# A two-direction state-space layer with mixture-of-experts gating: another way to pick the two experts, other hand-written orders, and another table set named ahead of softplus

## The chip, the cores and the metric

One Trainium2 chip, all 8 cores, each with 4 of the 32 clips and no traffic between them. The metric is the time on the device of the slowest core, in microseconds, as a median over runs.

## The reference, cut to what matters

Everything is float32. `x` is 32 clips of 750 frames of 64 channels, and three stages make 375 tokens of each clip.

1. Tokens: a depthwise convolution of 5 taps and stride 2, a normalization over the clip, a parametric ReLU. The result is `h`.
2. Mamba in two directions on the layer-normalized `h`. For each direction: `x` and `z` by matrix products, a causal convolution of 4 taps, SiLU, then `delta = softplus(dt @ dt_w.T + dt_b)`, `B` and `C`, and the recurrence over tokens for 128 channels with 16 states each: `s = exp(delta * A) * s + delta * x * B`, `y = sum over states of s * C`. Then `y + x * D`, times `silu(z)`, times the output matrix; the mean of both directions is added to `h`.
3. Mixture of experts on the layer-normalized `h`:

```python
logits = xf @ gate_w + gate_b          # 8 experts
probs = softmax(logits)
top2_vals, top2_idx = top_k(probs, 2)  # weight of all other experts: 0
for e in range(8):                     # hidden 128, exact GELU
    acc += cw[:, e, None] * (gelu(xf @ W1[e] + b1[e]) @ W2[e] + b2[e])
h = h + acc
```

## The kernel before, in words

A core has 4 clips and 2 directions, so 8 *units* (unit 2c is clip c forward, 2c+1 backward). The 128 channels x 16 states of a unit are cut into 4 *steps* of 32 channels x 16 states: 4 states x 32 channels lie on the partitions, 4 more states in the free dimension (4 x 375 tokens). This gives 32 steps, numbered 0 to 31.

One step goes through all engines:

- TensorE replicates `delta * x` over the partitions into `ps_du` (`replicate_du`, L653). It does so for step s+1 at the top of its list for step s, after it has waited until the drive of step s-1 is made.
- VectorE (`scan`, L987) multiplies this by B in two halves (L1001, the *drive*, into `ps_b`) and runs the recurrence in two halves (L1015, into `states`, 6 slots). Ahead of the recurrence of step s it waits for the decays, and from step 6 on for the job `sum` of unit (s-6)//4, which frees the slot.
- ScalarE makes the decays `exp(delta * A)` four steps ahead (`decays`, L813; for steps 0 to 3 by the jobs `spread`, L749), into 5 slots.
- GpSimd multiplies the states by C (`weight_states`, L1070).
- TensorE sums them over the states with the job `sum` of a unit (17 matrix products, L662), which waits for GpSimd to have weighted all four steps of the unit.

`delta` and B, C get onto the right partitions by way of DRAM: SP writes them out and reads them back replicated (`write_delta`, `read_delta`, `write_bc`, `read_bc`, L443 to L466), in the order of the list `DMAS` (L176), with waits inside, so that an entry holds all that stand behind it. SP also carries the gate weights of clips 0 to 2 this way (`write_weights`, `read_weights`).

All other work is cut into *jobs*, TensorE products into one of three PSUM banks that are used in turn (`BANKS`, `banks_of`, L196): `x`, `z`, `dt`, `bc`, `cen`, `var` make the inputs of a unit, `sum` and `out` finish it, `ecen`, `evar`, `logit`, `hid`, `trans`, `exp`, `base` are the experts' part. A job can start only when the job three places before it has been taken out of its bank by ScalarE or VectorE. From the marker `late` on there are seven banks. The order of the jobs on each engine is written out by hand: `BEFORE` (L67) holds what comes ahead of step 0, `BESIDE` (L81) what each engine does beside each step; on VectorE the key is (step, point): points 0 and 1 follow the two halves of the drive, points 2 and 3 the two halves of the recurrence, and (32, 0) is behind the last one. VectorE's own jobs are `gate` (times silu(z), L1020), `un`, `eun`, `prod` and `gather` (sum over experts), and the gating.

ScalarE holds one table set at a time. `table(name)` (L691) loads a set by hand when it differs from the last one so loaded: `SILU` for `x` and `z`, `SOFTPLUS` for `dt`, `GELU` for `hid`, `NATURAL` for all exponentials and logarithms. The job `dt` (L740) calls `table(SOFTPLUS)` and then `take`, which issues the ACTIVATE at L700.

Gating of a clip (`gating_op`, L932) is 17 small VectorE instructions on 125 x 24 elements (3 tokens x 8 experts on each partition): bias, maximum, subtraction, then equality against the maximum times `rank` (8 to 1, so that of equal values the first expert wins), a maximum of that, equality again, the same once more for the second expert, the sum of both choices; then, when ScalarE has made the exponentials (`exps`), their sum, reciprocal, and two products. Each waits for the one before it. Those of clips 0 and 1 are strewn one by one between the halves of the steps (`GATING_AT`, L183; `between`, L977), those of clips 2 and 3 come in one go behind the last step.

Of the kernel before, what the change touches and what calls it, by code (L numbers as in the profile page):

```python
# [23 lines left out]
P = 128  # L24
# [4 lines left out]
T = TOKENS  # L29
# [19 lines left out]
NATURAL, SILU, GELU, SOFTPLUS = "natural_log_exp_and_others", "silu_and_others", "gelu_and_others", "softplus_and_others"  # L49
# [3 lines left out]
for _name, _n in (("tok_w", TAPS), ("tok_b", 1), ("gamma", 1), ("beta", 1), ("alpha", 1), ("conv_b", 2), ("dt_b", 2),  # L53
# [9 lines left out]
    "gate_w": [P, EXPERTS], "gate_b": [CT, CHUNKS, EXPERTS], "rank": [CT, EXPERTS],  # L63
# [4 lines left out]
    'pe': [('warm', 15), ('warm', 14), ('warm', 10), ('warm', 9), ('warm', 8), ('warm', 2), ('warm', 7), ('warm', 12),  # L68
        ('warm', 6), ('warm', 1), ('warm', 13), ('mean', 0), ('warm', 0), ('warm', 5), ('warm', 4), ('warm', 11),
        ('warm', 16), ('wdt',), ('mean', 1), ('gvar', 0), ('warm', 3), ('gvar', 1), ('cen', 0), ('cen', 1),  # L70
        ('var', 0), ('var', 1), ('x', 0), ('x', 1), ('x', 2), ('z', 3), ('dt', 1), ('dt', 0), ('brep', 1),
        ('brep', 3), ('bc', 1), ('brep', 2), ('brep', 0), ('spread', 0), ('du', 0), ('bc', 0), ('spread', 1),
        ('du', 1)],
    'act': [('conv', 0), ('conv', 1), ('gvar', 0), ('wdt',), ('gvar', 1), ('half wo',), ('cen', 0), ('cen', 1),
        ('var', 0), ('var', 1), ('x', 1), ('x', 0), ('x', 2), ('z', 3), ('dt', 1), ('dt', 0), ('bc', 1),
        ('spread', 0), ('bc', 0), ('spread', 1), ('spread', 2), ('bc', 2)],
    'pool': [],
    'dve': [('conv', 0), ('conv', 1), ('mean', 0), ('mean', 1), ('prelu', 0), ('un', 0), ('un', 1), ('prelu', 1),
        ('brep', 1), ('brep', 3), ('du', 0), ('du', 1), ('brep', 2), ('brep', 0)],
# [3 lines left out]
        0: [('spread', 2), ('bc', 2)],  # L83
        2: [('spread', 3), ('x', 3), ('dt', 2), ('bc', 3)],
# [1025 lines left out]
```

## Time and profile before

| | us |
|---|---|
| median of 3 runs | 255.67 (255.65 to 256.72) |
| the profiled execution | 258.61 |
| its span on core 0, the slowest | 256.8 |
| spans of the 8 cores | 251.6 to 256.8 |
| busy, PE / DVE / ACT / POOL | 203.2 / 201.4 / 177.3 / 120.4 |
| granted clock of TensorE, core 0 | 0.814 of full speed |

Times in the trace count from the start of the span. A row of the timeline gives start, duration of the merged instructions, engine, line, operation, output <- inputs, their count, and in brackets the idle time ahead of them with what ended it. "issue" in the chain of waits is time in which an engine waited for nothing that the profile shows. VectorE's rows overlap by nearly 0.1 us each, so that the cost of an instruction is read from the start of the next.

### The profile page before, as it was taken

How to read it: one execution, taken by the hardware profiler on the slowest of the kernel's cores; microseconds unless marked ns; L12 is line 12 of the kernel's file. 1: busy time of each engine (PE TensorE's matmuls, PEld its weight loads, DVE VectorE, ACT ScalarE, POOL GpSimd, SP SyncE). 2: the span in 40 equal slices, each digit the busy share in tenths (PEclk: the TensorE clock that was granted, in tenths of full speed). 3: DMA queues.
4: the chain of work that ended last, by engine and by line, in shares of the span. 5: the costliest groups of instructions: out<-in, count | busy, mean ns of one | idle time of the engine just before them, and what ended most of it. 6: DMA issues, size and time to landing. Idle time of an engine off the chain costs nothing.

```text
span 256.8 us, 2814 instructions; the slowest of 8 cores (251.6 to 256.8 us)
## 1 busy us (share of the span) xinstructions
PE 203.2 (79%) x810; PEld 97.0 (38%) x810; DVE 201.4 (78%) x274; ACT 177.3 (69%) x295; POOL 120.4 (47%) x52
## 2 busy tenths in 40 slices
PE   0968897566964998985799686729879789999995
PEld 0943333222322434321344331412323444365744
DVE  0862259998889998999969998999899999507232
ACT  2227769998996897998752799993665373387731
POOL 0300000599646776578556576677555596300000
PEclk9977988866885788886578868685889999999798
DMA  6910045936196565292679139408900320060000
GB/s 134 251 57 0 0 126 126 208 73 161 56 201 134 120 119 127 52 210 62 143 171 205 25 81 204 117 2 165 188 6 4 74 47 4 2 142 8 10 7 15
DMA packets 19003, 24.63 MB, mean 96 GB/s; under 512 B 2560, under 2 KB 18348, under 8 KB 18988
## 3 DMA queue, kind: packets, MB, share of 16 engines
q1 hardware_dynamic: 18700, 24.29, 44.2%
q10 hardware_dynamic: 288, 0.16, 0.3%
q8 instruction: 7, 0.11, 0.2%
q14 instruction: 8, 0.07, 0.1%
HBM read 22.30 MB, written 2.15 MB: 95 GB/s over the span
## 4 chain that ended last, share of the span: by engine, by line
PE 37%; ACT 20%; DVE 17%; issue 12%; DMA 10%; POOL 1%; SPq 1%; DVEq 0%; ACTq 0%; POOLq 0%
PE ps_job L514 26%; DVE states L1015 10%; PE ps_du L514 9%; ACT dec L822 8%; ACT L694 5%; DMA drep<-delta_scratch 4%; DVE ps_b L1001 3%; DMA spread_w<-bc_scratch 3%; PE ps_b L514 3%; DMA x_or_prod<-in_x 2%; DVE h L850 2%; ACT L700 2%; POOL states L1076 1%; DMA delta_scratch<-delta 1%; ACT delta L700 1%
## 5 line engine op out<-in xcount | busy, mean ns | idle before, releaser
L1076 POOL TENSOR_TENSOR states<-states,bcrep 128x1500 f32<-128x1500 f32 (+1 forms) x32 | 106.0, 3318 | 87.0 <-DVE states L1015 85.1
L1015 DVE TENSOR_TENSOR_SCAN states<-dec,ps_b 128x750 f32<-128x750 f32 x64 | 107.1, 1701 | 0.0
L822 ACT ACTIVATE dec<-drep,decay 128x374 f32<-128x374 f32 x112 | 57.9, 594 | 9.0 <-DVE states L1015 6.7
L1001 DVE TENSOR_TENSOR ps_b<-ps_du,bcrep 128x750 f32<-128x750 f32 x64 | 57.9, 933 | 4.7 <-PE ps_du L514 4.6
L694 ACT ACT_TABLE_LOAD x36 | 46.2, 1283 | 1.3 <-PEq L1099 0.7
L514 PE MATMUL ps_du<-du,w_sel_d 128*128 128x375 f32 x64 | 34.0, 629 | 5.8 <-DVE ps_b L1001 3.1
L514 PE MATMUL ps_job<-states,w_sum_n 128*32 128x375 f32 x224 | 24.4, 588 | 5.0 <-POOL states L1076 5.0
L514 PE MATMUL ps_job<-eun,w_w 128*128 128x375 f32 x50 | 22.5, 559 | 1.5 <-DVE x_or_prod L914 1.5
L514 PEld LDWEIGHTS ps_du<-du,w_sel_d 128*128 128x128 f32 x64 | 14.0, 240 | 22.7 <-issue 18.7
L700 ACT ACTIVATE hidden<-ps_job,w_cols 128x375 f32<-128x375 f32 x25 | 13.9, 575 | 12.0 <-PE ps_job L514 11.7
L514 PE MATMUL ps_job<-xs,w_wbc 128*32 128x375 f32 x48 | 11.8, 580 | 6.6 <-issue 5.0
L514 PE MATMUL ps_job<-un,w_conv_rep 128*128 128x375 f32 x32 | 13.6, 572 | 2.3 <-ACT delta L700 1.5
L514 PEld LDWEIGHTS ps_job<-states,w_sum_n 128*32 128x32 f32 x224 | 7.5, 126 | 20.4 <-issue 13.9
L514 PEld LDWEIGHTS ps_job<-eun,w_w 128*128 128x128 f32 x50 | 9.6, 211 | 11.0 <-issue 5.3
L514 PE MATMUL ps_job<-h,w_twin 128*64 128x377 f32 (+1 forms) x22 | 8.7, 751 | 6.2 <-ACT bc L700 2.2
L514 PE MATMUL ps_job<-un,w_wz 128*128 128x375 f32 x16 | 8.4, 626 | 6.3 <-issue 5.7
L514 PE MATMUL ps_b<-w_average 128*128 128x128 f32 x34 | 7.3, 395 | 6.6 <-DMA w_average<-in_average 6.6
L514 PE MATMUL ps_job<-sq,w_average 128*128 128x377 f32 (+1 forms) x14 | 8.3, 700 | 3.3 <-ACT cen L700 3.3
L850 DVE SCALAR_TENSOR_TENSOR h<-x_or_prod,w_cols,h 128x375 f32<-128x375 f32 x8 | 5.6, 696 | 6.1 <-ACT h L715 5.9
L514 PE MATMUL ps_job<-hidden,w_w 128*64 128x375 f32 x48 | 10.3, 524 | 0.0
L514 PEld LDWEIGHTS ps_job<-un,w_conv_rep 128*128 128x128 f32 x32 | 6.9, 223 | 8.9 <-issue 5.5
L1059 POOL TENSOR_TENSOR x_or_prod<-x_or_prod 128x750 f32<-128x750 f32 (+1 forms) x4 | 5.0, 1246 | 10.1 <-DVE x_or_prod L914 10.0
(146 smaller groups left out, 246.2 us busy)
## 6 DMA issues: line engine op xcount, KB each, us to landing
bcrep<-bc_scratch SPq DMA_DIRECT2D x28, 375.0 KB, 7.7
drep<-delta_scratch SPq DMA_DIRECT2D x28, 187.5 KB, 4.1
spread_w<-bc_scratch SPq DMA_DIRECT2D x6, 375.0 KB, 6.3
delta_scratch<-delta SPq DMA_DIRECT2D x7, 187.5 KB, 2.0
x_or_prod<-in_x SPq DMA_DIRECT2D x2, 375.0 KB, 5.6
bcrep<-bc_scratch SPq DMA_DIRECT2D x4, 187.5 KB, 3.9
w_w<-in_w SPq DMA_DIRECT2D x1, 512.0 KB, 5.5
bc_scratch<-bc SPq DMA_DIRECT2D x8, 46.9 KB, 2.7
```

The lines of the kernel that those rows point to most:

```text
L514: return pe.matmul(*args, skip_group_check=True, **kw)
L694: act.preload_act_table_set(name)
L700: act.activation(to, bank(job)[0:rows, 0:columns], func, **kw).then_inc(taken(job), 1)
L822: ins = act.activation(dec[:, step % DEC_SLOTS, k * T + 1:k * T + T], drep[:, n % 2, g, seg(r)], ACT.Exp, scale=decay[:, 1, at:at + 1])
L850: v.scalar_tensor_tensor(h[:, n], x[:, n, parity, at:at + T], col("tok_w", tap), h[:, n], ALU.mult, ALU.add).then_inc(tap_added[n], 1)
L1001: v.tensor_tensor(ps_b[:, part].rearrange("p (a b) -> p a b", b=T), ps_du[:, step % 2, 0:T].unsqueeze(1).to_broadcast([P, NG // 2, T]), bc ...
L1015: v.tensor_tensor_scan(states[:, step % ST_SLOTS].rearrange(flat)[:, part][:, order], dec[:, step % DEC_SLOTS, r + i * half:r + i * half + ...
L1059: g.tensor_tensor(prod[:, 0:half], prod[:, 0:half], prod[:, half:2 * half], ALU.add).then_inc(gathered, 1)
L1076: g.tensor_tensor(states[:, step % ST_SLOTS, part], states[:, step % ST_SLOTS, part], bcrep[:, n % 2, 1, part], ALU.mult)\
```

## The change

The table set loaded ahead of softplus has another name:

```diff
-NATURAL, SILU, GELU, SOFTPLUS = "natural_log_exp_and_others", "silu_and_others", "gelu_and_others", "softplus_and_others"
+NATURAL, SILU, GELU, SOFTPLUS = "natural_log_exp_and_others", "silu_and_others", "gelu_and_others", "softplus"
```

The gating of a clip becomes 13 calls: bias; `max`, which gives the 8 logits of a token in descending order (one call for each of the 3 tokens of a partition); subtraction of the first of them; a copy of the first two into `two_best`, whose other six places hold 3e38; `match_replace`, which puts -3e38 where a logit is the first match of one of the eight (3 calls); then sum, reciprocal, product with "was replaced", product with the reciprocal. `rank`, its load and its copy go. Only the operations in `GATING_NEEDS` wait for an earlier one.

```diff
-                    act.wait_ge(gating, GATING_OPS * n + 2)
-                    act.activation(probs[:], logits[:], ACT.Exp).then_inc(exps_ready, 1)
+                    act.wait_ge(gating, GATING_OPS * n + 4)
+                    act.activation(probs[:], probs[:], ACT.Exp).then_inc(exps_ready, 1)
...
-                elif i > 1:
-                    v.wait_ge(gating, GATING_OPS * c + i - 1)
+                elif i in GATING_NEEDS:
+                    v.wait_ge(gating, GATING_OPS * c + GATING_NEEDS[i])
...
-                if i in (1, 4, 7, 10):
-                    ins = v.tensor_reduce(of_token, {1: logits, 4: candidate, 7: second_choice, 10: candidate}[i][:], AX.X, ALU.max)
...
+                if i in (1, 2, 3):
+                    ins = v.max(ordered[:, i - 1], logits[:, i - 1])
+                elif i == 4:
+                    ins = v.tensor_tensor(probs[:], logits[:], ordered[:, :, 0:1].to_broadcast([CT, CHUNKS, EXPERTS]), ALU.subtract)
+                elif i == 5:
+                    ins = v.tensor_copy(two_best[:, :, 0:2], ordered[:, :, 0:2])
+                elif i in (6, 7, 8):
+                    ins = v.match_replace(candidate[:, i - 6], two_best[:, i - 6], logits[:, i - 6], -BELOW_ALL)
...
+                    ins = v.scalar_tensor_tensor(probs[:], candidate[:], -BELOW_ALL, probs[:], ALU.is_equal, ALU.mult)
...
+            v.memset(two_best[:], BELOW_ALL)
```

Several of them now share a point, and six of clip 2 come beside step 31:

```diff
-GATING_AT = {0: (72, 87), 1: (91, 106)}
-GATING_OPS = 16
-GATING_EARLY = 13
+GATING_AT = {0: (73, 85), 1: (97, 102), 2: (125, 179)}
+GATING_OPS = 12
+GATING_EARLY = 9
+GATING_NEEDS = {4: 3, 5: 3, 6: 5, 10: 9, 11: 8, 12: 11}
+GATING_POINT = (0, 1, 1, 1, 2, 2, 3, 3, 3, 0, 1, 1, 2)
```

The orders `BEFORE`, `BESIDE` and `DMAS` are replaced as a whole. What the prediction speaks of:

```diff
 'pe' ahead of step 0, from x on
-('x', 0), ('x', 1), ('x', 2), ('z', 3), ('dt', 1), ('dt', 0), ('brep', 1), ('brep', 3), ('bc', 1), ('brep', 2), ('brep', 0), ('spread', 0), ('du', 0), ('bc', 0), ('spread', 1), ('du', 1)
+('x', 0), ('x', 1), ('x', 2), ('z', 3), ('bc', 0), ('dt', 0), ('dt', 1), ('brep', 3), ('brep', 2), ('brep', 0), ('brep', 1), ('spread', 0), ('du', 0), ('bc', 1), ('spread', 1), ('spread', 2), ('cen', 2)
 'act' ahead of step 0, from var on
-('var', 0), ('var', 1), ('x', 1), ('x', 0), ('x', 2), ('z', 3), ('dt', 1), ('dt', 0), ('bc', 1), ('spread', 0), ...
+('var', 0), ('var', 1), ('x', 0), ('x', 1), ('x', 2), ('z', 3), ('half wo',), ('bc', 0), ('dt', 0), ('dt', 1), ('spread', 0), ('bc', 1), ...
 'pe' beside the steps
-        3: [('z', 1), ('z', 2), ('cen', 2)],
-        4: [('z', 0), ('dt', 3), ('cen', 3)],
-        5: [('sum', 0), ('var', 3)],
+        3: [('dt', 2), ('x', 3), ('z', 0)],
+        4: [('dt', 3), ('bc', 3), ('var', 2), ('var', 3)],
+        5: [('sum', 0)],
...
-        9: [('dt', 4), ('sum', 1), ('x', 7)],
+        8: [('z', 1), ('dt', 5), ('bc', 5), ('dt', 4), ('sum', 1)],
...
-        20: [('sum', 4)],
-        21: [('logit', 1)],
+        21: [('hid', 0, 5), ('hid', 0, 2), ('sum', 4), ('hid', 0, 3), ('trans', 0), ('hid', 0, 7), ('evar', 1), ('hid', 0, 4)],
...
-        26: [('hid', 1, 5), ('hid', 1, 4), ('exp', 0, 2), ('out', 2)],
+        26: [('exp', 0, 3), ('exp', 0, 2), ('exp', 0, 1), ('trans', 1), ('out', 2)],
...
-        31: [('late',), ('exp', 1, 3), ('logit', 2), ('exp', 1, 2), ('hid', 2, 5), ('hid', 2, 7), ('sum', 7), ('trans', 2), ('hid', 2, 3), ('out', 3), ('hid', 2, 4), ('hid', 2, 6), ...
+        31: [('hid', 2, 6), ('hid', 2, 1), ('exp', 1, 2), ('hid', 2, 4), ('sum', 7), ('trans', 2), ('out', 3), ('hid', 2, 7), ('base', 1), ('ecen', 3), ('late',), ('hid', 2, 5), ...
 'dve' beside the steps
-        (6, 0): [('gate', 0)],
-        (7, 2): [('un', 2), ('un', 3)],
+        (6, 2): [('un', 2), ('gate', 0)],
+        (6, 3): [('un', 3)],
...
-        (31, 0): [('prod', 1, 1)],
-        (31, 1): [('prod', 1, 0)],
+        (30, 2): [('prod', 1, 1)],
+        (31, 1): [('prod', 1, 3), ('prod', 1, 0)],
```

```diff
-DMAS = [('load', 'w1'), ('write delta', 1), ('read delta', 1), ('write bc', 0), ('write bc', 1), ('read bc', 0), ('read bc', 1), ...
+DMAS = [('write delta', 1), ('write bc', 0), ('read delta', 1), ('write bc', 1), ('load', 'w1'), ('read bc', 0), ('read bc', 1), ('load', 'w2'), ...
```

By the lists, `table` changes the set 36 times before, 6 of them to `SOFTPLUS`, and 42 times after, 7 of them to `SOFTPLUS`.

## Rows read from the trace of the kernel before

**Rows 1.** Stretches: length, busy PE, PEld, DVE, ACT, POOL; PE clock, DMA share, GB/s
```profile
165.00:190.00 25.00, 17.95 (x68) 6.04 (x66) 23.94 (x39) 16.47 (x31) 16.17 (x6) 0.71 0.49 93
190.00:216.00 26.00, 22.83 (x110) 11.06 (x110) 26.00 (x26) 13.63 (x22) 18.57 (x8) 0.99 0.16 31
216.00:257.00 41.00, 37.26 (x178) 21.90 (x176) 16.06 (x52) 21.61 (x35) 3.15 (x3) 0.93 0.13 29
```

**Rows 2.** Timeline of VectorE: a bare step, a small instruction, both ends of the loop
```profile
37.82 1.79 DVE L1001 TENSOR_TENSOR ps_b<-ps_du,bcrep 128x750 f32<-128x750 f32 x2 [1.22 <-PE ps_du L514]
...
108.12 1.77 DVE L1001 TENSOR_TENSOR ps_b<-ps_du,bcrep 128x750 f32<-128x750 f32 x2
...
113.03 1.77 DVE L1001 TENSOR_TENSOR ps_b<-ps_du,bcrep 128x750 f32<-128x750 f32 x2
...
140.31 0.16 DVE L952 TENSOR_TENSOR logits<-logits,ps_b 125x24 f32<-125x24 f32 x1
140.38 1.71 DVE L1015 TENSOR_TENSOR_SCAN states<-dec,ps_b 128x750 f32<-128x750 f32 x1
...
214.66 1.69 DVE L1015 TENSOR_TENSOR_SCAN states<-dec,ps_b 128x750 f32<-128x750 f32 x1
```

**Rows 3.** Timeline of VectorE: its waits inside the loop
```profile
63.77 1.79 DVE L1001 TENSOR_TENSOR ps_b<-ps_du,bcrep 128x750 f32<-128x750 f32 x2 [1.25 <-PE ps_du L514]
...
71.36 0.55 DVE L1026 TENSOR_TENSOR yz<-ps_job,sz 128x375 f32<-128x375 f32 x1 [1.73 <-PE ps_job L514]
...
129.13 1.79 DVE L1001 TENSOR_TENSOR ps_b<-ps_du,bcrep 128x750 f32<-128x750 f32 x2 [0.84 <-PE ps_du L514]
...
133.15 0.55 DVE L1026 TENSOR_TENSOR yz<-ps_job,sz 128x375 f32<-128x375 f32 x1 [1.78 <-PE ps_job L514]
...
157.05 0.55 DVE L1026 TENSOR_TENSOR yz<-ps_job,sz 128x375 f32<-128x375 f32 x1 [0.79 <-PE ps_job L514]
...
182.39 0.61 DVE L914 SCALAR_TENSOR_TENSOR x_or_prod<-ps_job,w_cols,spread_w 128x375 f32<-128x375 f32 x1 [1.06 <-DMA spread_w<-bc_scratch]
```

**Rows 4.** Groups by line and form: the table loads (count, busy us, mean ns)
```profile
L694 ACT ACT_TABLE_LOAD x36 | 46.2, 1283 | 1.3 <-PEq L1099 0.7
...
L700 ACT ACT_TABLE_LOAD x6 | 7.7, 1283 | 0.0
```

**Rows 5.** Timeline of ScalarE around the first softplus
```profile
29.50 1.28 ACT L694 ACT_TABLE_LOAD   x1
30.78 1.28 ACT L700 ACT_TABLE_LOAD   x1
32.08 1.04 ACT L700 ACTIVATE delta<-ps_job,w_cols 128x375 f32<-128x375 f32 x2
```

**Rows 6.** The chain of waits (start us, us, what)
```profile
54.97 1.28 ACT L700
```

**Rows 7.** Timeline of TensorE: ahead of step 0, two sums, two late jobs
```profile
32.70 3.27 PE L514 MATMUL ps_job<-xs,w_wbc 128*32 128x375 f32 x26 [1.65 <-ACT delta L700]
...
36.79 0.94 PE L514 MATMUL ps_du<-du,w_sel_d 128*128 128x375 f32 x2
...
173.95 5.23 PE L514 MATMUL ps_job<-states,w_sum_n 128*32 128x375 f32 x32 [5.01 <-POOL states L1076]
...
216.40 1.53 PE L514 MATMUL ps_b<-eun,w_w 128*128 128x375 f32 x4 [0.37 <-DVE states L1015]
...
218.49 2.74 PE L514 MATMUL ps_du<-states,w_sum_n 128*32 128x375 f32 x32
```

**Rows 8.** Timeline of VectorE: two gating operations behind the loop
```profile
217.58 0.19 DVE L950 TENSOR_REDUCE ps_b<-logits 125x3 f32<-125x24 f32 x1
217.80 0.18 DVE L952 TENSOR_TENSOR logits<-logits,ps_b 125x24 f32<-125x24 f32 x1
```

**Rows 9.** Timeline of GpSimd: the first weighting of states
```profile
47.78 3.36 POOL L1076 TENSOR_TENSOR states<-states,bcrep 128x1500 f32<-128x1500 f32 x1 [37.66 <-DVE states L1015]
```

**Rows 10.** DMA issues: the load of w1, and its median us to landing
```profile
w_w<-in_w SPq DMA_DIRECT2D x1, 512.0 KB, 5.5
```

More of the change, by code:

```diff
@@ new lines @@
+        1: [('spread', 3)],
+        2: [('bc', 2), ('cen', 3)],
+        3: [('dt', 2), ('x', 3), ('z', 0)],
+        4: [('dt', 3), ('bc', 3), ('var', 2), ('var', 3)],
+        5: [('sum', 0)],
+        7: [('x', 5), ('x', 7), ('x', 4)],
+        8: [('z', 1), ('dt', 5), ('bc', 5), ('dt', 4), ('sum', 1)],
+        9: [('z', 4)],
+        11: [('out', 0), ('dt', 7), ('ecen', 0), ('x', 6), ('z', 2), ('bc', 7)],
+        12: [('dt', 6), ('bc', 4)],
+        13: [('sum', 2), ('bc', 6), ('z', 7)],
@@ new lines @@
+        14: [('z', 6), ('evar', 0)],
+        16: [('z', 5), ('hid', 0, 1)],
+        17: [('sum', 3), ('logit', 0), ('hid', 0, 0), ('out', 1)],
+        19: [('hid', 0, 6)],
+        20: [('ecen', 1)],
+        21: [('hid', 0, 5), ('hid', 0, 2), ('sum', 4), ('hid', 0, 3), ('trans', 0), ('hid', 0, 7), ('evar', 1),
+            ('hid', 0, 4)],
+        22: [('logit', 1)],
+        25: [('exp', 0, 0), ('sum', 5)],
+        26: [('exp', 0, 3), ('exp', 0, 2), ('exp', 0, 1), ('trans', 1), ('out', 2)],
@@ new lines @@
+        27: [('hid', 1, 3), ('hid', 1, 5)],
+        28: [('hid', 1, 0), ('ecen', 2), ('hid', 1, 7), ('hid', 1, 2), ('hid', 1, 4), ('hid', 1, 1), ('hid', 1, 6),
+            ('sum', 6)],
+        29: [('evar', 2), ('base', 0)],
+        30: [('exp', 1, 1), ('hid', 2, 2), ('hid', 2, 3), ('exp', 1, 3), ('logit', 2), ('exp', 1, 0), ('hid', 2, 0)],
+        31: [('hid', 2, 6), ('hid', 2, 1), ('exp', 1, 2), ('hid', 2, 4), ('sum', 7), ('trans', 2), ('out', 3),
+            ('hid', 2, 7), ('base', 1), ('ecen', 3), ('late',), ('hid', 2, 5), ('evar', 3), ('exp', 2, 1),
+            ('exp', 2, 2), ('exp', 2, 3), ('exp', 2, 0), ('hid', 3, 7), ('hid', 3, 6), ('logit', 3), ('hid', 3, 1),
+            ('hid', 3, 4), ('hid', 3, 0), ('hid', 3, 2), ('hid', 3, 3), ('base', 2), ('trans', 3), ('hid', 3, 5),
+            ('spr', 3, 0), ('spr', 3, 1), ('spr', 3, 2), ('exp', 3, 2), ('exp', 3, 0), ('exp', 3, 1), ('exp', 3, 3),
+            ('spr', 3, 3), ('base', 3)],
@@ L183 @@
-GATING_AT = {0: (72, 87), 1: (91, 106)}
-GATING_OPS = 16
-GATING_EARLY = 13
+        (6, 2): [('un', 2), ('gate', 0)],
+        (6, 3): [('un', 3)],
+        (9, 2): [('gate', 1)],
+        (14, 2): [('gate', 2)],
+        (15, 3): [('eun', 0)],
+        (17, 3): [('gate', 3)],
+        (22, 1): [('gate', 4)],
+        (22, 3): [('eun', 1)],
+        (25, 1): [('prod', 0, 0)],
+        (26, 0): [('gate', 5), ('prod', 0, 2), ('prod', 0, 3)],
+        (26, 2): [('prod', 0, 1)],
+        (29, 2): [('gate', 6)],
```

176 lines of the change are left out of this document (57 added, 119 removed).

## The prediction

> **What bounds the kernel now.** I read the stretches first, then VectorE's timeline, then the groups of table loads, and last the chain of waits. The span falls into three parts. Up to 37.8 us the inputs of unit 0 are made. From the first drive at 37.82 to the end of the last recurrence at 216.35 the 32 steps run [rows 2]; this is VectorE's part. From there to 256.8 us TensorE works off what is left: it is busy for 37.3 of the last 41 us [rows 1].
>
> In the loop, a step with nothing beside it costs VectorE 4.91 us (113.03 - 108.12), and a gating instruction put between two others 0.07 to 0.09, since it overlaps both [rows 2]. So the 178.5 us of the loop are 32 x 4.91 = 157.1; 7 gates, 2 `un`, 3 `eun` and 6 `prod`, read from the next start at 0.46, 0.45, 0.44 and 0.52, together 8.6; 34 gating instructions and the copy of `rank` at 0.08, 2.8. That is 168.5, and 10.0 are left. Seven waits make 8.7 of these [rows 3] (six are shown; that at 103.19 is the like of the first, 1.25 for `ps_du`); 1.3 are small gaps. A ScalarE instruction less is thus worth something only where it ends one of these waits, or stands on the way to the first drive.
>
> **Part 1: the name of the table set.** ScalarE loads a table 42 times: 36 by `table`, and 6 more at L700, where the softplus is issued, each right behind a load by hand [rows 4, 5]. `table` goes to `SOFTPLUS` 6 times. So the set named by hand doesn't hold the function, and a second load has been put in. With a set that holds it, these 6 go, 6 x 1.283 = 7.7 us of ScalarE. But the new lists switch 42 times: six loads more elsewhere take the 7.7 us back. ScalarE's busy time stays at about 177 us; only the places change. Three of the six second loads inside the loop stand on the chain of waits: one is shown, the two others are alike [rows 6].
>
> What does a load cost? The rows show 1.28 us from one start to the next and the softplus 0.02 behind it [rows 5]. The Trainium skill (ScalarE: Activation LUTs, What ACT_TABLE_LOAD costs) gives 1283 ns and a drain of about 1380 ns more for every switch; with it, the way to the first drive would shorten by 2.66, not 1.28. The trace has the duration, and no room for a drain at any of the loads that I looked at.
>
> **Part 2: ahead of step 0.** In the old order TensorE waits 1.65 us for the first delta and then runs through to the first replication [rows 7]. In the new one ScalarE takes z until 29.5, halves `wo` (0.3, formerly earlier and hidden), takes bc 0 (0.4), loads once (1.28), and delta of unit 0 is there at about 31.9 instead of 33.1 (32.08 + 1.04, the second of two [rows 5]). brep 3 runs under this load, since its bank is free. Behind it come brep 2, brep 0, brep 1, spread 0 and du 0 at 0.8 to 0.9 us each, and du 0 ends near 36.1 where it ended at 37.7 [rows 7]. **-1.6**. Lower bound 0 (another product, the `half wo`, waits in its place), upper 2.5 (the load, and bc 1 which no longer stands in between). One memset more and the lost load of `rank` (3.9 KB) cost nothing: VectorE waits for x then, which lands at about 6 us.
>
> **Part 3: VectorE's work in the loop.** `prod` goes from 6 to 7 before the last recurrence, +0.5. Gating: 2 clips of 13 calls, and 6 calls of clip 2. The trace has no sort and no match. If a match is two instructions (values in, replace), this is 38 instructions at 0.08 = 3.0 against 2.8. A sort of 8 elements on 125 partitions is nearest to the small reductions, so I take the same 0.08; were it the 0.22 that a small operation takes with a wait for the one before [rows 8], 21 such would add 2.9. With 0.4 on top for the unknown: 169.6, **+1.1** (bounds 0 and 4). The waits that the gating loses cost nothing before: each operation stood half a step behind the one it needs.
>
> **Part 4: waits in the loop.** The waits at 63.77, 103.19 and 129.13 (3.3) are for `ps_du`: the replication stands in TensorE's list behind jobs that wait for a bank, and ScalarE frees that bank late, behind the double loads. In the new list z 1, z 2, cen 2 are out of step 3; I follow TensorE there: the last replication ahead of step 5 comes before dt 3, and the one for step 6 is free at about 60.5, when dt 3 is taken; it is wanted at 65.7. They go. At 71.36 the wait is for sum 0. GpSimd started weighting at 47.78, when B, C of unit 0 had landed [rows 9], and works at 3.3 us a step. In the new order the read goes out at about 38.8, behind w1, which moved from the front of the queue to a place behind write bc 1. It carries 512 KB and takes 5.5 us to land [rows 10], up to half of which the read has to share; so GpSimd starts at 45 to 47.5, four steps and skip 0 and 1 behind them (0.6 each) are 14.5, and the sum ends at 62.2 to 67.2 by its two durations, 2.7 and 5.2 [rows 7]. It is wanted at 67.4 by the recurrence of step 6. That wait goes too, -1.7, without much to spare. w2 moves ahead of write bc 2, where the next read waits for GpSimd until 60 us anyway: nothing. The wait at 182.39 for the gate weights (1.06) goes: trans 0 stands at step 21, not 23, and its consumer at step 25. The other two gate waits, 2.6, I leave as they are, and the 1.3 of gaps. New ones: prod (0, 2) stands at step 26, point 0, and exp (0, 2) is two jobs behind the replication, 0.8; sum 1 ahead of the replication of step 10, 0.5. Left are 5.2 of 10.0: **-4.8** (bounds: +8, and -10, all gone).
>
> **Part 5: behind the loop.** Before, hid (2, 5), (2, 7), (2, 3), (2, 4), (2, 6) lie behind the last recurrence; now hid (2, 7) and (2, 5). Two such jobs take 1.53 us [rows 7], three less are 2.1 at most, of which I count **-2.0**. TensorE has room for them earlier: 3.2 us idle between 190 and 216 [rows 1]. Gating of clip 2 gets 5 calls shorter here and clip 3's needs 16 instructions, not 17, with fewer waits, some 1 us; but trans 2 stands behind sum 7 and trans 3 behind base 2 on a TensorE that is full, so this is worth nothing. Were TensorE ahead, it would be worth up to that 1 us.
>
> **Sum.** -1.6 + 1.1 - 4.8 - 2.0 = -7.3 us. Against the profiled execution's own 258.61 (span 256.8 and 1.8 around it) this is 251.3. That execution was 2.9 above the median of 255.67, so the median becomes **248.4**.
>
> **The rivals.**
>
> *New waits as large as the old.* The lists can be no better on the chip than the old ones: 10 us idle again, on other gates and replications. For it: dense lists at steps 8, 21 and 28 (26 products at step 21, with trans 0 waiting for gating and hid (0, 7) for gate 4 ahead of a replication). Against: following step 21 by the rows, the replication is 0.5 us ahead of its need. Then -1.6 + 1.1 - 2.0 = -2.5: 253.2.
>
> *Slower: TensorE at its low level.* A sum takes 5.2 us in one stretch and 2.7 in another [rows 7]; the granted clock was 0.71 around the first and 0.93 to 0.99 late [rows 1]. In the new lists four sums (1, 4, 5, 6) stand directly ahead of a replication. If each of them holds VectorE up by this difference of 2.5, that is +10 on the forecast: 258.4. It turns slower than before when the loop's waits and gaps pass 5.2 + 7.3 = 12.5 us. Against: at each of these I find half a microsecond or more to spare even with 5.2.
>
> *The set doesn't hold softplus.* Then a second load stays at all 7 switches, 49 loads. The way to the first drive is 1.28 longer, and the four on tight places cost as much again: 248.4 + 5 x 1.28 = 254.8.
>
> *A drain behind every load.* The switch would be worth 1.38 more ahead of step 0, where one load goes: 247.0. In a sentence by itself: this is what the skill's figure in part 1 would give.
>
> **How the numbers follow.** Forecast 0.66; waits as before 0.19; low level of TensorE 0.08; set without softplus 0.05; drain 0.02. About 0.5% (1.3 us, so below 254.4 or above 256.9) can be told from no change. Faster: 0.66 + 0.02, of the second case 0.13, of the fourth 0.02: 0.83. Same: 0.05 of the second and 0.03 of the fourth: 0.08. Slower: 0.08 and 0.01 of the second: 0.09. The forecast's own range, with the bounds of parts 2 to 5 taken half way, is 245.5 to 251.5. To hold 8 in 10 the range goes from 245.0 to 254.6, which takes in most of the second case and leaves out the third.
>
> **What would show it.** Table loads: 42 at the line of `table` and none where softplus is issued. First drive near 36.2, last recurrence ending near 210, so 173 to 175 us of loop with waits of 5 to 6 us; TensorE's part behind it 38 to 38.5. ScalarE busy 177 us as before. A sort or match in the loop that moves the next start by over 0.1 would show part 3 wrong; a wait over 2 us for `ps_du` behind a sum speaks for the slower rival; a loop end at 214 or later for the second case. If the loop ends at 210 and the span at 251 or more, part 5 is wrong: the early end would only have met a full TensorE.

## The result, and the profile after

The changed kernel takes **248.56 us** (median of 4 runs, 247.81 to 250.01), the kernel before 255.66 on the same chip: a ratio of 0.971 [0.967, 0.976], faster. In some executions one die takes over 1% longer than the other, at a lower granted clock; the ratios are formed from the others. The profiled execution took 250.01, with a span of 248.2 on its slowest core, core 1; the eight spans go from 242.6 to 248.2.

The busy times on the page of after, and its table loads:

```profile
PE 196.6 (79%) x810; PEld 93.8 (38%) x810; DVE 197.3 (79%) x270; ACT 177.7 (72%) x295; POOL 120.2 (48%) x52
...
L687 ACT ACT_TABLE_LOAD x42 | 53.9, 1283 | 1.5 <-PEq L1082 0.7
```

There are 42 loads at the line of `table` and none where softplus is issued; before, 36 and 6 [rows 4]. ScalarE's busy time is what it was, 177.7 against 177.3.

ScalarE's timeline around the first softplus has one load where [rows 5] had two:

```profile
29.99 1.28 ACT L687 ACT_TABLE_LOAD   x1
31.28 1.04 ACT L693 ACTIVATE delta<-ps_job,w_cols 128x375 f32<-128x375 f32 x2
```

VectorE's timeline: the first drive, every later wait of 0.3 us or more inside the loop, and the last recurrence.

```profile
35.56 1.79 DVE L983 TENSOR_TENSOR ps_b<-ps_du,bcrep 128x750 f32<-128x750 f32 x2 [0.48 <-PE ps_du L507]
...
55.91 1.79 DVE L983 TENSOR_TENSOR ps_b<-ps_du,bcrep 128x750 f32<-128x750 f32 x2 [0.62 <-PE ps_du L507]
...
67.84 1.72 DVE L997 TENSOR_TENSOR_SCAN states<-dec,ps_b 128x750 f32<-128x750 f32 x1 [0.33 <-PE ps_job L507]
...
134.13 0.95 DVE L983 TENSOR_TENSOR ps_b<-ps_du,bcrep 128x750 f32<-128x750 f32 x1 [0.47 <-PE ps_du L507]
...
156.01 0.55 DVE L892 TENSOR_TENSOR eun<-cen,ps_job 128x375 f32<-128x375 f32 x1 [0.85 <-ACT ps_job L778]
...
205.49 1.70 DVE L997 TENSOR_TENSOR_SCAN states<-dec,ps_b 128x750 f32<-128x750 f32 x1
```

The seven waits of [rows 3], 8.7 us, have become four of 2.3. The first drive starts at 35.56, not 37.82 [rows 2], and the last recurrence ends at 207.2, not 216.35. The stretches, with the columns of [rows 1]:

```profile
36.00:207.00 171.00, 133.19 (x521) 57.09 (x522) 168.72 (x183) 139.72 (x231) 115.02 (x42) 0.86 0.58 121
207.00:248.00 41.00, 37.33 (x176) 21.31 (x174) 12.15 (x45) 21.23 (x34) 2.78 (x3) 0.95 0.15 29
```

VectorE works 168.7 of the 171 us of the loop. Behind it TensorE is as full as before: busy for 37.3 of the last 41 us. On this core the part behind the loop has not become shorter.

The slowest core is another one in each execution, so the steps are better read as medians over the eight cores of one profiled execution. "Loop" is from the start of the first recurrence to the end of the last, "waits" is VectorE's idle time in it as the brackets of its timeline give it, both read on each core. In us:

| kernel | first recurrence | loop | waits | loop less waits | behind the loop | span |
|---|---|---|---|---|---|---|
| before | 39.5 | 175.8 | 7.9 | 168.0 | 39.3 | 255.5 |
| after | 37.9 | 168.2 | 0.8 | 167.4 | 38.4 | 244.6 |
| difference | -1.6 | -7.6 | -7.1 | -0.6 | -0.9 | -10.9 |

A typical core won 10.9 us. The slowest core stood 1.3 us above the median core before (256.8 to 255.5) and stands 3.6 above it after (248.2 to 244.6), so the two profiled executions are 8.6 apart (258.61 to 250.01). The medians are 7.1 apart, since the profiled execution of before lay 2.9 above its median and that of after 1.5.

"Loop less waits" is not pure work. VectorE's instructions overlap by nearly 0.1 us, and each wait takes this overlap away once; fewer waits make this column smaller too.

### The profile page after: what moved, and what is told of

The parts are those of the page before. It is cut to its first block, busy times and chain, and to the rows that moved or that the text cites. A ratio compares the mean times of both kernels' runs of the same rounds, so it can differ in the third digit from the quotient of the medians.

```text
span 248.2 us, 2805 instructions; the slowest of 8 cores (242.6 to 248.2 us)
## 1 busy us (share of the span) xinstructions
PE 196.6 (79%) x810; PEld 93.8 (38%) x810; DVE 197.3 (79%) x270; ACT 177.7 (72%) x295; POOL 120.2 (48%) x52
## 4 chain that ended last, share of the span: by engine, by line
PE 39%; DVE 23%; issue 16%; ACT 14%; DMA 7%; SPq 0%; DVEq 0%; ACTq 0%
PE ps_job L507 31%; DVE states L997 11%; DVE ps_b L983 6%; ACT dec L815 5%; PE ps_du L507 5%; DMA spread_w<-bc_scratch 4%; ACT L687 3%; PE ps_b L507 3%; ACT dec L749 2%; DVE h L843 2%; DMA x_or_prod<-in_x 2%; DVE x_or_prod L904 1%; DVE yz L1008 1%; ACT hidden L693 1%; DMA bc_scratch<-weight_t 1%
## 5 line engine op out<-in xcount | busy, mean ns | idle before, releaser
L983 DVE TENSOR_TENSOR ps_b<-ps_du,bcrep 128x750 f32<-128x750 f32 x64 | 57.0, 932 | 1.6 <-PE ps_du L507 1.6
L507 PE MATMUL ps_du<-du,w_sel_d 128*128 128x375 f32 x64 | 30.9, 583 | 15.7 <-DVE ps_b L983 15.7
L507 PE MATMUL ps_job<-eun,w_w 128*128 128x375 f32 x54 | 25.4, 586 | 4.9 <-ACT hidden L693 1.8
L507 PEld LDWEIGHTS ps_du<-du,w_sel_d 128*128 128x128 f32 x64 | 12.4, 220 | 31.6 <-issue 29.1
L693 ACT ACTIVATE hidden<-ps_job,w_cols 128x375 f32<-128x375 f32 x27 | 15.2, 574 | 11.6 <-PE ps_job L507 11.3
L507 PEld LDWEIGHTS ps_job<-eun,w_w 128*128 128x128 f32 x54 | 11.6, 232 | 15.5 <-issue 4.4
L507 PE MATMUL ps_job<-un,w_conv_rep 128*128 128x375 f32 x32 | 12.6, 535 | 4.8 <-DVE un L876 1.9
L507 PE MATMUL ps_job<-hidden,w_w 128*64 128x375 f32 x48 | 10.2, 524 | 1.6 <-DVE yz L1008 1.0
L892 DVE TENSOR_TENSOR eun<-cen,ps_job 128x375 f32<-128x375 f32 x4 | 2.1, 535 | 10.7 <-ACT ps_job L778 10.7
L507 PE MATMUL ps_job<-xs,skip 128*128 128x375 f32 x16 | 7.6, 559 | 2.6 <-issue 2.3
L507 PE MATMUL ps_job<-xs,w_wbc 128*32 128x375 f32 x48 | 9.4, 486 | 0.2 <-ACT delta L693 0.2
## 6 DMA issues: line engine op xcount, KB each, us to landing
bc_scratch<-bc SPq DMA_DIRECT2D x8, 46.9 KB, 5.0
```

The lines of the kernel that those rows point to most:

```text
L507: return pe.matmul(*args, skip_group_check=True, **kw)
L693: act.activation(to, bank(job)[0:rows, 0:columns], func, **kw).then_inc(taken(job), 1)
L892: v.tensor_tensor(eun[:], cen[:, 0, 0:T], bank(("evar", n))[:, 0:T], ALU.mult).then_inc(taken(("evar", n)), 1)
L983: v.tensor_tensor(ps_b[:, part].rearrange("p (a b) -> p a b", b=T), ps_du[:, step % 2, 0:T].unsqueeze(1).to_broadcast([P, NG // 2, T]), bc ...
```

## The experiments

My first theory was the prediction's: the lists end the waits. The rival was that the name of the set does, by taking the second loads out of ScalarE's way. The first four kernels ran together on one chip, the next four on another, the last four on a third.

**The name alone, and all but the name**

```diff
-NATURAL, SILU, GELU, SOFTPLUS = "natural_log_exp_and_others", "silu_and_others", "gelu_and_others", "softplus_and_others"
+NATURAL, SILU, GELU, SOFTPLUS = "natural_log_exp_and_others", "silu_and_others", "gelu_and_others", "softplus"
```

The first kernel is the one before with this line; the second is the one after without it.

> The kernel before with the table set's name changed and nothing else; the old orders and the old gating stay. Expected of both theories: 36 table loads, none at the line where softplus is issued. Theory A (the orders make most of the gain, the loads only what stands on the path): 1.3 us ahead of the first recurrence, and of the three waits of 3.3 us in the loop about half, so 252 to 254.4 us, ratio 0.986 to 0.995. Theory B (the double load was the fault, and the new orders only follow from it): the three waits go whole and others with them, 249 to 251 us, ratio 0.974 to 0.982.

> The kernel after with the old name of the table set, so that 7 second loads come back, 49 in all. Theory A: the new orders leave ScalarE slack of several us in the loop, so only the load ahead of step 0 is paid, 1.3 us, and at most one or two more: 249.5 to 251.5 us, ratio to before 0.976 to 0.984. Theory B: each second load costs on a tight place, 7 x 1.28 = 9 us: 255 to 258 us, ratio near 1.

The name alone: 251.13 us, 0.978 [0.973, 0.983]. All but the name: 253.59, 0.988 [0.980, 0.996]. The first is what theory B expected of the ratio (0.974 to 0.982); the second lies between the two theories, which expected 0.976 to 0.984 and nearly 1. So one word in one line brings most of the gain, and the lists and the gating bring some of it without the word. Over the cores the loop of the name alone is 168.0 us with 0.9 of waits, where the whole change has 168.2 and 0.8. Its slowest core, with the old lists and the old gating, has these waits of 0.3 us or more in the loop:

```profile
67.19 0.55 DVE L1026 TENSOR_TENSOR yz<-ps_job,sz 128x375 f32<-128x375 f32 x1 [0.71 <-PE ps_job L514]
...
90.06 3.32 DVE L1015 TENSOR_TENSOR_SCAN states<-dec,ps_b 128x750 f32<-128x750 f32 x2 [0.93 <-PE ps_job L514]
...
150.19 0.55 DVE L1026 TENSOR_TENSOR yz<-ps_job,sz 128x375 f32<-128x375 f32 x1 [1.23 <-PE ps_job L514]
174.77 0.61 DVE L914 SCALAR_TENSOR_TENSOR x_or_prod<-ps_job,w_cols,spread_w 128x375 f32<-128x375 f32 x1 [0.43 <-DMA spread_w<-bc_scratch]
```

None is for `ps_du` on this core, though not one replication has moved in TensorE's list, and the gate's wait at 133.15 of [rows 3] is gone too. "Loop less waits" is 167.1, 0.9 less than before with the very same 179 instructions: that is the overlap that the ended waits give back. The second kernel has 42 loads and 7 more at the softplus line, 49 in all; the new lists and the gating alone leave 4.4 us of waits in a loop of 172.1. So each of the two takes waits away by itself, the name 7.0 of the 7.9 and the lists 3.5, and both together hardly more than the name.

How such a load becomes a wait can be followed in the trace of before, core 0, ScalarE and TensorE:

```profile
95.22 1.28 ACT L700 ACT_TABLE_LOAD   x1
96.51 0.57 ACT L700 ACTIVATE delta<-ps_job,w_cols 128x375 f32<-128x375 f32 x1
...
97.14 3.37 PE L514 MATMUL ps_job<-un,w_conv_rep 128*128 128x375 f32 x8 [1.48 <-ACT delta L700]
```

ScalarE takes delta out of its bank 1.3 us late, behind the second load; TensorE sits idle for 1.48 us until then, and is busy from there to the replication that VectorE wants. VectorE's wait at 103.19 for it is 1.25 us.

**The gating alone, and all but the gating**

The third kernel is the one before with the 13 calls, at the old steps; the fourth is the one after with the old 17 operations, which I had to place.

```diff
 gating alone, against before (and the 13 calls with their waits, as in the change)
-GATING_OPS = 16
-GATING_EARLY = 13
+GATING_OPS = 12
+GATING_EARLY = 9
+GATING_NEEDS = {4: 3, 5: 3, 6: 5, 10: 9, 11: 8, 12: 11}
+GATING_POINT = (0, 1, 1, 1, 2, 2, 3, 3, 3, 0, 1, 1, 2)
 all but the gating, against after (and the 17 operations with rank, as before)
-GATING_AT = {0: (73, 85), 1: (97, 102), 2: (125, 179)}
-GATING_OPS = 12
-GATING_EARLY = 9
+GATING_AT = {0: (72, 85), 1: (92, 105), 2: (125, 179)}
+GATING_OPS = 16
+GATING_EARLY = 13
```

> The kernel before with the new gating (sort, match, replace) at the old places, with the old orders and the old name. Theory A: within 0.5 us of before, since in the loop a gating instruction costs 0.07 to 0.09 us whatever it does, and behind the loop TensorE is full; ratio 0.998 to 1.002. Rival: the gating behind the loop stood on the path to the gate weights' round trip through DRAM, so that 1 us or more is gained: ratio 0.995 or less.

> New orders and new name with the old 17 gating operations, one to a point, placed from (18, 0) and (23, 0) on, and three of clip 2 beside step 31. Theory A: as the kernel after within 1.5 us, so 248.5 to 250 us, ratio to before 0.972 to 0.978; what is lost is at the transpositions of clips 0 and 1, which come three or four points later than in the kernel after, and 1 us of gating behind the loop. Rival (the shorter gating is what lets the new orders work): trans 0 holds the replication of step 23 and trans 1 that of step 28, 2 to 4 us lost: 250.5 to 252.5 us.

The gating alone took 262.68 us (258.9 to 264.11) beside 257.55, slower than either theory expected. In three of its four executions cores 0 and 1 were granted 0.80 to 0.81 of the clock, so what follows rests on VectorE's own instructions. Its loop less waits is 171.8 us, 3.8 more than before, and 171.6 or more on every core. The timeline of core 0, VectorE and GpSimd, shows where (each ends at start + duration):

```profile
159.57 3.35 POOL L1063 TENSOR_TENSOR states<-states,bcrep 128x1500 f32<-128x1500 f32 x1 [1.55 <-DVE states L1001]
...
160.34 2.61 DVE L956 SCALAR_TENSOR_TENSOR probs<-candidate,probs 125x24 f32<-125x24 f32 x1
...
167.72 3.37 POOL L1063 TENSOR_TENSOR states<-states,bcrep 128x1500 f32<-128x1500 f32 x1 [4.80 <-DVE states L1001]
168.42 0.29 DVE L944 MAX8 ordered<-logits 125x8 f32<-125x8 f32 x3
169.47 1.66 DVE L946 TENSOR_TENSOR probs<-logits,ordered 125x24 f32<-125x24 f32 x1
...
190.64 0.17 DVE L956 SCALAR_TENSOR_TENSOR probs<-candidate,probs 125x24 f32<-125x24 f32 x1
```

An operation on 24 elements takes 2.61 us in one place and 0.17 in another. Both long ones end with the GpSimd instruction beside them: 162.95 and 162.92, 171.13 and 171.09. Both read two operands in SBUF; the MAX8 beside the same GpSimd instruction reads one and isn't held. The subtraction of clip 0 took 0.98. The three are 5.25 us, 4.7 more than at 0.17 each. The Trainium skill (SBUF — State Buffer, Who interferes with whom) states that a VectorE instruction with two SBUF inputs contends with a GpSimd instruction that reads SBUF, and one with at most one such input, outside VectorE's two-port modes, does not; the trace agrees, with 2.61 against 0.17 us for the one and 0.10 for each MAX8 beside GpSimd for the other. In the old gating the places `of_token`, `rank` and `first_choice` lay in PSUM, and none of its operations was held in that way.

All but the gating took 257.65 us, 1.002 [0.998, 1.007], where even the rival had expected 252.5 at most: with the old gating, placed as I placed it, the rest brings nothing. VectorE's waits over 1.4 us in its loop, on the slowest core:

```profile
60.10 1.79 DVE L997 TENSOR_TENSOR ps_b<-ps_du,bcrep 128x750 f32<-128x750 f32 x2 [3.08 <-DMA bcrep<-bc_scratch]
...
161.27 0.18 DVE L940 TENSOR_TENSOR logits<-ps_job,w_gate_b 125x24 f32<-125x24 f32 x1 [1.45 <-PE ps_job L510]
...
191.99 1.79 DVE L997 TENSOR_TENSOR ps_b<-ps_du,bcrep 128x750 f32<-128x750 f32 x2 [2.95 <-PE ps_du L510]
...
202.50 0.55 DVE L1022 TENSOR_TENSOR yz<-ps_job,sz 128x375 f32<-128x375 f32 x1 [2.20 <-PE ps_job L510]
```

The first is for a transfer at step 4, where w1 stands ahead. The last three are there on all cores. TensorE's list has trans 1 ahead of the replication of step 28, and the longer gating, which I started five points earlier (92 against 97) and which ends four later (108 against 104), delivers its last product late. TensorE on the same core:

```profile
185.11 1.41 PE L510 MATMUL ps_job<-w_ident,weight 125*8 125x125 f32 x6 [6.11 <-DVE weight L970]
```

It sits idle for 6.11 us until that product is there, and VectorE then waits 2.95 and 2.20 us for what stands behind. So the new lists need the shorter gating or better places than mine for the old one; this run doesn't tell these two apart.

**The gating alone, one point away**

```diff
-GATING_AT = {0: (72, 87), 1: (91, 106)}
+GATING_AT = {0: (73, 86), 1: (93, 106)}
```

Of clip 0 the first part comes one point later and the second one point earlier (the expectation has it later); of clip 1 the first part comes two points later.

> The same as e3 (old orders, old name, new gating) with the gating of clip 0 one point later in both parts and that of clip 1 two points later in the first and as it was in the second, so that the subtraction and the product with 'was replaced', which read two tensors in SBUF, come behind the second half of a recurrence or two points behind the start of GpSimd's weighting. Theory C (VectorE is held while GpSimd reads SBUF): both instructions take 0.15 to 0.3 us everywhere instead of up to 1.7 and 2.6, the loop without its waits falls from 170.7 to 167 us, and the time is 3 to 4 us under that of e3 and within 1 us of before. Rival (the new operations are dear in themselves or by their number): the 1.7 and 2.6 stay, and so does the time of e3.

259.68 us, 1.003 [0.999, 1.007]. The subtraction now takes 184 ns at most on any core, the product 176, and loop less waits is 167.2. The same two kinds of row on core 0:

```profile
162.06 3.37 POOL L1063 TENSOR_TENSOR states<-states,bcrep 128x1500 f32<-128x1500 f32 x1 [2.27 <-DVE states L1001]
...
167.03 0.16 DVE L946 TENSOR_TENSOR probs<-logits,ordered 125x24 f32<-125x24 f32 x1
...
167.25 3.36 POOL L1063 TENSOR_TENSOR states<-states,bcrep 128x1500 f32<-128x1500 f32 x1 [1.82 <-DVE states L1001]
```

The subtraction ends at 167.19, 0.06 us ahead of GpSimd's start. It is the place, not the operation, that costs. In itself the new gating saves up to 0.8 us of VectorE's work (168.0 to 167.2, with about as many waits), and the time shows nothing of it: the waits are still 7.5 us. After has these operations in such gaps; its own rows of VectorE and GpSimd:

```profile
128.34 3.37 POOL L1059 TENSOR_TENSOR states<-states,bcrep 128x1500 f32<-128x1500 f32 x1 [1.88 <-DVE states L997]
...
133.43 0.15 DVE L942 TENSOR_TENSOR probs<-logits,ordered 125x24 f32<-125x24 f32 x1
...
133.65 3.36 POOL L1059 TENSOR_TENSOR states<-states,bcrep 128x1500 f32<-128x1500 f32 x1 [1.94 <-DVE states L997]
...
144.61 3.43 POOL L1059 TENSOR_TENSOR states<-states,bcrep 128x1500 f32<-128x1500 f32 x1 [1.56 <-DVE states L997]
...
147.83 0.24 DVE L952 SCALAR_TENSOR_TENSOR probs<-candidate,probs 125x24 f32<-125x24 f32 x1
```

The subtraction ends at 133.58, before 133.65; the product starts 0.2 us before GpSimd ends and ends with it (148.07 and 148.04).

**The second loads put back, ahead of step 0 or in the loop**

Both are the kernel with the name alone, and have a load of the wrong set ahead of the right one, as before: one with 1 of them, ahead of step 0, the other with 5, in the loop (37 and 41 loads).

```diff
+                    if loaded_table[0] != SOFTPLUS and n < 2:     # the other kernel: n >= 2
+                        table("softplus_and_others")
```

> e1 (old orders, new name) with a second table load put back ahead of the first softplus only, ahead of step 0. Theory D (a load there is paid once, on the way to the first recurrence, and nothing multiplies it): 1.3 us over e1, first recurrence 1.3 us later, the loop's waits as in e1 (1 to 4.5 us). Rival (the early load shifts everything that ScalarE has to do and brings the later waits back): 3 us or more over e1.

> e1 with the second loads put back at the five later switches only, in steps 2 to 12. Theory D: the loop's waits return, from 2 to 3 us to 8 to 10, so 5 to 6 us over e1, and the first recurrence starts as in e1. Rival (the loads in the loop are covered and it was the first one that mattered): within 1 us of e1.

The one ahead of step 0: 252.62 us, 0.971 [0.967, 0.974], and the first recurrence at 39.6, 1.9 later than with the name alone (the load is 1.28; the cores of one kernel differ by 2 us there, so nothing is read from the rest). Its waits in the loop are 3.5 us. The five in the loop: 258.13, 0.996 [0.993, 0.999]; the waits are back, 8.4 us over the cores. On its slowest core, its larger waits for TensorE in the loop:

```profile
62.40 1.79 DVE L1003 TENSOR_TENSOR ps_b<-ps_du,bcrep 128x750 f32<-128x750 f32 x2 [0.66 <-PE ps_du L514]
70.70 0.55 DVE L1028 TENSOR_TENSOR yz<-ps_job,sz 128x375 f32<-128x375 f32 x1 [2.46 <-PE ps_job L514]
...
103.40 1.79 DVE L1003 TENSOR_TENSOR ps_b<-ps_du,bcrep 128x750 f32<-128x750 f32 x2 [1.25 <-PE ps_du L514]
129.45 1.79 DVE L1003 TENSOR_TENSOR ps_b<-ps_du,bcrep 128x750 f32<-128x750 f32 x2 [0.96 <-PE ps_du L514]
133.46 0.55 DVE L1028 TENSOR_TENSOR yz<-ps_job,sz 128x375 f32<-128x375 f32 x1 [1.78 <-PE ps_job L514]
157.40 0.55 DVE L1028 TENSOR_TENSOR yz<-ps_job,sz 128x375 f32<-128x375 f32 x1 [0.92 <-PE ps_job L514]
```

These are the first six of the seven waits of [rows 3], one by one, with nothing but 5 x 1.28 = 6.4 us of loads added. That decides between the theories: ScalarE's second loads made the waits. It also shows which of them: the waits for a sum or a gate (70.70, 133.46, 157.40), too, which the rows put down to TensorE. The seventh, for the gate weights, is no work of theirs: seven of the eight cores of the name alone have it, too (0.3 to 1.7 us).

The clock has a part in the sizes. All cores of the kernel with the load ahead of step 0 and six of the one with five in the loop were granted 0.80 to 0.82, and only two of the name alone. Between cores at that clock the waits are 2.7 (2.1 and 3.3, name alone), 3.5 (one load ahead) and 8.7 us (five in the loop); between the others they are 0.7 and 5.4. So the five loads bring back 6.0 us of waits on the one kind and 4.7 on the other, and before, with 8.7 and 7.0, has hardly more.

**w1 at the front of the queue again**

In the profile of after, four cores wait 0.3 to 1.2 us for `bcrep` at step 4, behind w1's transfer, and that transfer takes 7.0 us to land on the slowest core, not 5.5 [rows 10] (5.6 to 8.1 over the cores, 5.1 to 5.6 before).

```diff
-DMAS = [('write delta', 1), ('write bc', 0), ('read delta', 1), ('write bc', 1), ('load', 'w1'), ...
+DMAS = [('load', 'w1'), ('write delta', 1), ('write bc', 0), ('read delta', 1), ('write bc', 1), ...
```

> The kernel after with the load of w1 back at the front of the DMA list. If w1's 512 KB ahead of the first reads of B and C are what makes the drive of step 4 wait for DMA (0.3 to 1.2 us on four cores of the kernel after, up to 3.1 in e4), this wait goes, GpSimd starts 1 to 2 us earlier, and the time falls by 0 to 1 us: ratio to before 0.966 to 0.972. Rival: the reads share the DMA engines with those of delta anyway, the wait stays, no difference to the kernel after.

> w1 first (as e8), on the same chip as the kernel after: 0 to 1 us faster than e9, since the wait for DMA ahead of the drive of step 4 (0.3 to 1.2 us on four of eight cores) is gone and nothing else moves. Rival: no difference, the slowest core being another one.

248.54 us, 0.955 [0.949, 0.961], on the second chip, where before took 259.20, and without the kernel after beside it; 248.53, 0.969 [0.960, 0.979], on the third, with it. The wait for `bcrep` is gone on all eight cores both times. On the third chip the median span falls from 243.7 to 242.6, and the time stays: 248.53 against 248.42. Another core is the slowest (246.5), with a wait of 1.9 us for something else. In the loop, where the move works, the median core wins 0.6 us (168.0 to 167.4). So the place of w1 costs a typical core that much and the kernel nothing that shows.

**After and the name alone once more, side by side**

> The kernel after once more, beside e10, e11 and e12 on one chip. Ratio to before 0.955 to 0.972, depending on how slow this chip runs the kernel before.

> The kernel before with the new name alone (as e1), on the same chip as the kernel after. By e1 and the first run of the kernel after, the name carries 70 to 80% of the gain: 1.5 to 3 us slower than e9. If the new orders and the gating brought nothing by themselves, e10 would be within 0.5 us of e9; if they brought half, 3.5 us slower or more.

After: 248.42 us, 0.969 [0.960, 0.979]. The name alone: 250.37, 0.975 [0.965, 0.986]. The name brings 2.5 of the 3.1 per cent; lists and gating bring the rest, 1.95 us by the medians, though the two intervals overlap. (On the first chip lists and gating without the name bring 1.2 per cent; what each brings depends on which comes first.) The cores say it more clearly: median spans of 243.7 and 245.7, and the difference lies behind the loop, 37.6 against 39.9, with loops of 168.0 and 167.9. In after's profile here the slowest core (247.6) is one on which the move of w1 bites, by its timeline in the loop:

```profile
58.00 1.79 DVE L983 TENSOR_TENSOR ps_b<-ps_du,bcrep 128x750 f32<-128x750 f32 x2 [1.54 <-DMA bcrep<-bc_scratch]
...
73.01 1.72 DVE L997 TENSOR_TENSOR_SCAN states<-dec,ps_b 128x750 f32<-128x750 f32 x1 [3.40 <-PE ps_job L507]
```

On this core w1 took 9.5 us to land, and GpSimd started to weight states at 51.9, where the other seven started at 46.9 to 49.3; the second wait is for sum 0, which needs its first four weightings.

**Without the trip of clip 2's gate weights**

In the profiled execution of after, the slowest core's read of these weights took 9.67 us, in the chain of waits, and VectorE waited for it:

```profile
215.26 9.67 DMA spread_w<-bc_scratch
```

```profile
225.01 0.61 DVE L904 SCALAR_TENSOR_TENSOR x_or_prod<-ps_job,w_cols,spread_w 128x375 f32<-128x375 f32 x1 [2.18 <-DMA spread_w<-bc_scratch]
```

This kernel leaves out the write and the read, and clip 2 is weighted with the gate weights of an earlier clip.

```diff
-    ('write w', 0), ('read delta', 7), ('read w', 0), ('read bc', 7), ('write w', 1), ('read w', 1), ('write w', 2),
-    ('read w', 2)]
+    ('write w', 0), ('read delta', 7), ('read w', 0), ('read bc', 7), ('write w', 1), ('read w', 1)]
-                        v.wait_ge(w_in[n], 16 * PAIR)
+                        v.wait_ge(w_in[min(n, 1)], 16 * PAIR)
```

> The kernel after without the round trip of clip 2's gate weights through DRAM; its products take the weights of clip 1, so the right weights of clip 2 are left out. Theory E (behind the loop the trip is what took the 2 us that the shorter list should have given): the wait of VectorE for these weights (up to 2.2 us on the slowest core, 0 to 0.7 on the others) goes and the part behind the loop is 1 us or more shorter on every core, 36.5 to 37.5 us. Rival (TensorE has the work, and the list was only two jobs shorter): the part behind the loop stays at 38 to 38.5 us but on the cores with that wait.

249.53 us, 0.976 [0.968, 0.984], no faster than after, and behind the loop 37.6, as after's 37.6. The trip is no general cost; it made that one core late in that one execution.

## Why the prediction came out right, and where it was wrong

The time was forecast at 248.4 and is 248.56. Not every step of it held: **part 4**, the largest, named the wrong cause for most of its waits, and the number came out by misses that offset each other.

*Part 1, the set.* Held: 42 loads at one line, none at the other, ScalarE's busy time unchanged. No room for a drain here or in any other kernel; a load and what ScalarE does next are never less than 1.29 us apart from start to start, and in most cases no more. But the step went on to say "only the places change", as if it mattered little whose loads these were. It was the larger part of the change.

*Part 2, ahead of step 0.* Forecast -1.6, measured -1.6 over the cores (39.5 to 37.9). The name alone gives the same (37.7 and 37.8, and 39.6 again with the one second load put back); I had credited the reordered list with a part of it. In the kernel with the new list but not the new name the first recurrence is at 39.3: the list is worth 0.2.

*Part 3, VectorE's work.* Forecast +1.1, measured -0.6; but that is mostly overlap given back by the ended waits. Against the name alone, which has as few waits, it is +0.3 (167.1 to 167.4): one `prod` more, 0.5, and the gating a little cheaper. A MAX8 costs 0.07 us from start to start, a match 0.14 with both its instructions, so the price of 0.08 each held. The bound of +2.9 above it had the right order, for the wrong reason: not that a sort may be slow, but that an operation with both inputs in SBUF is held until GpSimd ends. That is 4.7 us for three of them when they meet GpSimd, and 0.07 for each when it falls between. After meets it once on its slowest core, for 0.1 us.

*Part 4, the waits in the loop.* Forecast 10.0 to 5.2 us and credited to where the replications, sum 0 and trans 0 stand in the new lists. Measured 7.9 to 0.8 over the cores. The step failed twice. Its cause: with the old lists and the right name the waits are 0.9; with the new lists and the old name 4.4; with the old lists and second loads in the loop 8.4. The lists can end waits, but not those that the name has ended already. I had read that three of these loads stand on the chain of waits, and that ScalarE frees the bank late "behind the double loads", and then set their removal off against the six new switches in a sum of busy time. A load between a bank being full and its being freed costs its length on the path, as at 95.22 in before; one elsewhere need cost nothing. And its size: the two gate waits of 2.6 us that "I leave as they are" were of the same making and went too. Two new waits were forecast, 0.8 ahead of prod (0, 2) and 0.5 at the replication of step 10; neither came, and others of 0.3 to 0.9 did. GpSimd was to start at 45 to 47.5 for sum 0; it started at 47.8 to 49.7 (before: 45.6 to 49.8), as w1 holds up the reads by more than I allowed, and with w1 first at 42.8 to 47.4. Two things in the step held. The wait for the gate weights at 182.39 is ended by the lists, as said: the name alone has it on seven cores, after on none. And at the lower clock the lists do more: the two cores of the name alone at 0.81 to 0.82 wait 2.1 and 3.3 us, the four of after's second profile at 0.81 to 0.83 at most 0.4.

*Part 5, behind the loop.* Forecast -2.0; measured -0.9 over the cores in the first profile and -1.7 in the second (39.3 to 37.6). In every kernel the cores fall into groups here. With the old lists they take 39.0 to 39.3 or 40.3 to 40.7 (one 41.2); with the new lists 36.7 to 37.1 or 38.1 to 38.6 (one 41.0). What goes with the later group is one stretch of some 3.3 us at the lower of TensorE's two clocks. Two cores of before, the first in the later group and the second in the earlier, both from about 24.6 to 28.6 us behind the end of their loops:

```profile
241.00:245.00 4.00, 4.00 (x15) 2.55 (x15) 0.00 (x0) 1.40 (x3) 0.00 (x0) 0.57 0.08 24
```

```profile
242.00:246.00 4.00, 4.00 (x20) 2.61 (x20) 0.00 (x0) 2.79 (x6) 0.00 (x0) 1.00 0.08 24
```

TensorE is busy in all of both, at a granted clock of 0.57 and of 1.00, and gets through 15 and through 20 matrix products. Every core of the later group with the old lists has such a stretch 25 to 30 us behind the loop, and none of the earlier one. With the new lists it lies 23 to 27 us behind the loop, or in the loop's last 4 us. Only the kernel with the old gating differs, where all cores take 38.4 to 38.9. Three of before's eight cores had the stretch, and seven of after's. Like compared with like, the part is 2.1 to 2.4 us shorter; the name alone stays at 39.9 and 40.6 by the medians, and the kernels with the new lists but without the name or without the gating have 38.4 and 38.5. So the size held, and here the new lists are the cause (three jobs, at 1.53 us for two, are 2.3 rather than the 2.1 I wrote). What the step left out is that more cores would meet the lower clock. It failed on the slowest core of the first profile (41.0), by the read of 9.67 us.

*The sum.* The five parts over the cores are -1.6, -0.6, -7.1 and -0.9 (part 1 being nothing by itself), 10.2 of the 10.9 measured, where I had -7.3. I left out that the time is the slowest core's and that cores are held up one by one: by w1's transfer, by a gate-weight read. The slowest core stands 2.3 us further above the median core than before, and that left 8.6 between the profiled executions, 1.3 more than forecast. I had then taken off the 2.9 us by which before's profiled execution lay above its median; after's lay only 1.5 above. That took the 1.3 back, and 0.2 more. So the forecast of 248.4 is within 0.2 us of the median by luck; the profiled execution, which I had forecast at 251.3, took 250.01.

*The rivals.* Waits as large as before: not so, 0.8 us. TensorE at its low level: in the second profile of after four cores were granted 0.805 to 0.826 and had loops of 167.4 to 167.8, no longer than those at 0.90; nor does the clock explain the gain in the loop. Six of before's cores were granted 0.80 to 0.81 in the profile and have a median loop of 176.7; the two at 0.87 to 0.88 have 174.7, still 6.5 above after. Up to 2 us of a core's 7.6 can thus be the clock's. The set that doesn't hold softplus: excluded by the 42 loads. The drain: excluded by the pitch of 1.29.

**Left open:** why the stretch at the lower clock behind the loop falls on some cores and not on others. Open too is whether better places for the old gating would let the new lists gain without the new one.

## What to carry to other kernels

Count the table loads by line: a load at the line of a function, right behind one made by hand, says that the named set lacks the function, and it costs not its share of busy time but up to its length wherever the engine has a bank to free. Before crediting an order with a wait that ends, ask what made the wait, and try the smallest part of the change alone. Small VectorE operations beside a busy GpSimd want one operand outside SBUF, or a place between its instructions; one point in the list decided between 0.17 and 2.61 us.

## What the runs showed of the hardware that was not expected

A 125x24 product took 2.61 us and a subtraction 1.66 on VectorE while GpSimd ran one tensor_tensor of 3.4 us, where both take 0.17 alone. MAX8 on 125x8 costs 0.07 us, three of them 0.28; a match costs 0.14, with its value load at 0.08 and its replacement at 0.15 overlapping. The load of w1, 512 KB, took 5.5 us at the front of the queue and 7.0 behind four other entries, and one read of 375 KB took 9.67 us where the median of its kind was 7.4. One stretch of 3.3 us at TensorE's lower clock, on some cores only, goes with 1.3 to 1.7 us more behind the loop.
